# First attention of a conv-attention hybrid: position products regrouped, four unread matmuls per step, low products moved in the order

### What is the reference?

```python
attn = jnp.einsum('bqd,bkd->bqk', q * scale, k)
Rh, Rw = rel_pos_h[coords], rel_pos_w[coords]
rq = q.reshape(Bw * NH, WS, WS, HD)
rel_h = jnp.einsum('bhwc,hkc->bhwk', rq, Rh)      # "position products", table 0: one per row
rel_w = jnp.einsum('bhwc,wkc->bhwk', rq, Rw)      # table 1: one per column
attn = (attn.reshape(..., WS, WS, WS, WS) + rel_h[..., :, None] + rel_w[..., None, :]).reshape(...)
attn = jax.nn.softmax(attn, axis=-1)
out = (attn @ v)...
return out @ proj_w.T + proj_b
```

### What was edited?

The queries for the position products are put in natural order (16x16 per image, not by region) when GpSimd copies them, with three strided copies in place of one. A product then takes one whole row or column of 16 tokens of all 6 image-and-group blocks, 96 columns: 32 products a pass in 8 jobs of 4, in place of 62 in 7. The copies out of PSUM split into two or three regions each. Job 6 now stands with job 5 in step `h == 0`, job 7 in `h == 1`. `weighted_low` moves ahead of the step's job. `max_narrow` gets four matmuls of 196 columns behind its wait, into columns of bank 0 that nothing reads.

```diff
+KEEP = 4
                 def queries(it, m):
-                    pool.tensor_copy(QN[C2:P, m, :], QKH[0:C2, m, :].bitcast(F32)).then_inc(qn_ok.sem, 1)
+                    for token, natural in query_regions():
+                        ins = pool.tensor_copy(natural(QN[C2:P, m, :]), token(QKH[0:C2, m, :].bitcast(F32)))
+                    ins.then_inc(qn_ok.sem, 1)
...
-                for n in (0, 1, 2, 3, 4, 6, 5):
+                for n in range(NJOB):
...
                 def max_narrow(n):
                     h = n % NH
                     mxw_ok.wait(pe, 0, n + 1)
+                    for _ in range(KEEP):
+                        mm(PS[:, 0, KEYS + NAB:512], W[:, 0, 0:P], W[:, 2, 0:512 - KEYS - NAB], start=True, stop=True)
...
                     if 0 <= s < LAST:
                         weighted_high(s)
+                        weighted_low(s)
                     if h == 0:
                         if later(it + 1):
                             positions(it + 1, 5)
+                            positions(it + 1, 6)
                     elif h == 1:
                         if later(it + 1):
-                            positions(it + 1, 6)
+                            positions(it + 1, 7)
...
-                    if 0 <= s < LAST:
-                        weighted_low(s)
                     if n < LAST:
                         max_narrow(n)
...
-POSITION_BANK = (7, 6, 7, 6, 7, 7, 6)
+NJOB = 8
+JOB = 4
+POSITION_BANK = (7, 6, 7, 6, 7, 7, 6, 6)
...
 def position_products(n):
+    for k in range(JOB):
+        x = n % 4 * JOB + k
+        def queries(t, x=x):
+            q = t.rearrange("p g (i r c) -> p (g i) r c", i=2, r=HW)
+            return q[:, :, :, x] if n // 4 else q[:, :, x, :]
+        def out(b, k=k):
+            if n // 4:
+                return b[0:C2, 0:JOB * 6 * HW].rearrange("p (k y r) -> p k y r", k=JOB, r=HW)[:, k, :, :]
+            return b[0:C2, 0:JOB * 6 * HW].rearrange("p (y k c) -> p y k c", k=JOB, c=HW)[:, :, k, :]
+        yield n // 4, x % WS, queries, out
 def position_copies(n):
+    table, first = n // 4, n % 4 * JOB
+    inside = min(WS - first, JOB)
...
+    yield (lambda b: src(b, slice(0, inside), slice(0, WS))), (lambda t: dst(t, 0, QA_W, WS, here, slice(0, WS)))
+    if table:
+        yield (lambda b: src(b, slice(0, inside), slice(WS, HW))), (lambda t: dst(t, OFF_B, PAIR, WS, here, slice(0, EDGE)))
+        if inside < JOB:
+            yield (lambda b: src(b, slice(inside, JOB), slice(0, HW))), (lambda t: dst(t, OFF_A, OFF_B, EDGE, slice(0, EDGE), slice(0, HW)))
...
+def query_regions():
+    for lo, hi, rows, cols in ((0, QA_W, slice(0, WS), slice(0, WS)), (OFF_A, OFF_B, slice(0, HW), slice(WS, HW)),
+                               (OFF_B, PAIR, slice(WS, HW), slice(0, WS))):
...
```

More of the change, by code:

```diff
@@ L377, in store_positions @@
                 def store_positions(it):
-                    for n in (5, 6):
+                    for n in (5, 7):
                         wait_read(sp, POSITION_BANK[n], "positions", it, n)
@@ L481, in queries @@
                     if m == 0:
-                        wait_full(pool, POSITION_BANK[6], "positions", it - 1, 6) if it else None
+                        wait_full(pool, POSITION_BANK[7], "positions", it - 1, 7) if it else None
                     wait_high(pool, bank, "qk", it, m)
@@ L485, in queries @@
                     qn_ok.wait(pool, it, 2 * m)
-                    pool.tensor_copy(QN[C2:P, m, :], QKH[0:C2, m, :].bitcast(F32)).then_inc(qn_ok.sem, 1)
+                    for token, natural in query_regions():
+                        ins = pool.tensor_copy(natural(QN[C2:P, m, :]), token(QKH[0:C2, m, :].bitcast(F32)))
+                    ins.then_inc(qn_ok.sem, 1)
                     qn_ok.wait(pool, it, 2 * m + 1)
                     wait_read(pool, bank, "qk", it, m)
-                    pool.tensor_copy(QN[0:C2, m, :], QKL[0:C2, m, :].bitcast(F32)).then_inc(qn_ok.sem, 1)
+                    for token, natural in query_regions():
+                        ins = pool.tensor_copy(natural(QN[0:C2, m, :]), token(QKL[0:C2, m, :].bitcast(F32)))
+                    ins.then_inc(qn_ok.sem, 1)
                 def gather_sums(n):
@@ L641, in _ @@
                             high_positions(it + 1, 5)
+                            high_positions(it + 1, 6)
                         if first(it - 1):
@@ L645, in _ @@
                         if later(it + 1):
-                            high_positions(it + 1, 6)
+                            high_positions(it + 1, 7)
                     elif h == 3:
@@ L827, in _ @@
                             low_positions(it + 1, 5)
+                            low_positions(it + 1, 6)
                         if first(it - 1):
@@ L831, in _ @@
                         if later(it + 1):
-                            low_positions(it + 1, 6)
+                            low_positions(it + 1, 7)
                     elif h == 3:
@@ L923, in positions @@
                         for k, t in enumerate((BDS, BDH)):
-                            ins = mm(out(PS[:, bank, :]), t[:, table, WS - 1 - w:WS - 1 - w + HD, :].rearrange("p c j -> p (c j)"), queries(QN), start=(k == 0), stop=(k == 1))
+                            ins = mm(out(PS[:, bank, :]), t[:, table, WS - 1 - w:WS - 1 - w + HD, :].rearrange("p c j -> p (c j)"), queries(QN[:, :, :]), start=(k == 0), stop=(k == 1))
                     ins.then_inc(full[bank].sem, 1)
@@ L1144, in bank_jobs @@
             add(7, "positions", it + 1, 5, 1)
+            add(6, "positions", it + 1, 6, 1)
         elif h == 1:
-            add(6, "positions", it + 1, 6, 1)
+            add(6, "positions", it + 1, 7, 1)
         elif h == 2:
@@ L1175, in bank_jobs @@
     return ranks, highs
[L1178 to L1186, removed]
-def position_products(n):
[L1192 to L1203, removed]
@@ L1206, in position_copies @@
-def position_copies(n):
[L1209 to L1222, removed]
+def position_products(n):
+    for k in range(JOB):
[8 more added lines that the diff above has]
+        yield n // 4, x % WS, queries, out
@@ new lines, in position_copies, with src, dst @@
+def position_copies(n):
+    table, first = n // 4, n % 4 * JOB
+    inside = min(WS - first, JOB)
+    def src(b, ks, os):
+        if table:
+            return b[0:C2, 0:JOB * 6 * HW].rearrange("p (k g i r) -> p g i r k", k=JOB, g=NG3, i=2)[:, :, :, os, ks]
+        return b[0:C2, 0:JOB * 6 * HW].rearrange("p (g i k c) -> p g i k c", g=NG3, i=2, k=JOB)[:, :, :, ks, os]
+    def dst(t, lo, hi, width, rows, cols):
+        if table:
+            rows, cols = cols, rows
+        return t[table * C2:(table + 1) * C2, :, lo:hi].rearrange("p g (i r c) -> p g i r c", i=2, c=width)[:, :, :, rows, cols]
+    here = slice(first, first + inside)
+    yield (lambda b: src(b, slice(0, inside), slice(0, WS))), (lambda t: dst(t, 0, QA_W, WS, here, slice(0, WS)))
+    if table:
+        yield (lambda b: src(b, slice(0, inside), slice(WS, HW))), (lambda t: dst(t, OFF_B, PAIR, WS, here, slice(0, EDGE)))
+        if inside < JOB:
+            yield (lambda b: src(b, slice(inside, JOB), slice(0, HW))), (lambda t: dst(t, OFF_A, OFF_B, EDGE, slice(0, EDGE), slice(0, HW)))
+    else:
+        yield (lambda b: src(b, slice(0, JOB), slice(WS, HW))), (lambda t: dst(t, OFF_A, OFF_B, EDGE, slice(first, first + JOB), slice(0, EDGE)))
+        if inside < JOB:
+            yield (lambda b: src(b, slice(inside, JOB), slice(0, WS))), (lambda t: dst(t, OFF_B, PAIR, WS, slice(0, EDGE), slice(0, WS)))
@@ L1225, in diagonal @@
+def query_regions():
+    for lo, hi, rows, cols in ((0, QA_W, slice(0, WS), slice(0, WS)), (OFF_A, OFF_B, slice(0, HW), slice(WS, HW)),
+                               (OFF_B, PAIR, slice(WS, HW), slice(0, WS))):
+        width = cols.stop - cols.start
+        yield (lambda t, lo=lo, hi=hi, width=width: t[:, lo:hi].rearrange("p (i r c) -> p i r c", i=2, c=width)), \
+            (lambda t, rows=rows, cols=cols: t.rearrange("p (i r c) -> p i r c", i=2, r=HW)[:, :, rows, cols])
 def diagonal(v, pitch):
```

### Where does the old version spend its time?

How to read it: one execution, slowest core, us unless ns; L and a number is a source line. 1 busy time by engine, 2 the same in 40 slices (tenths; PEclk the granted TensorE clock), 3 DMA queues, 4 the chain that set the end, 5 groups by cost and what they waited for, 6 DMA issues and landing times. The chain is left out here.

```text
span 1081.5 us, 17372 instructions
## 1 busy us (share of the span) xinstructions
PE 806.0 (75%) x5442; PEld 744.7 (69%) x5443; DVE 563.2 (52%) x1434; ACT 370.8 (34%) x925; POOL 307.2 (28%) x369
## 2 busy tenths in 40 slices
PE   4858788998878556698798798797277679999900
PEld 2747778988767533697697697796176669999800
DVE  6346567576694443455565565455454534444423
ACT  4213556676676402302202202200234434444400
POOL 7103346464474621402102102200265000000065
PEclk9655768798998555886797797795579889999955
DMA  5682533561621040000100100000545321111163
GB/s 185 198 175 89 128 92 84 127 170 37 162 52 32 1 142 0 15 1 7 38 0 4 40 0 3 28 1 30 156 148 196 109 77 56 52 57 55 44 197 102
DMA packets 58435, 83.49 MB, mean 77 GB/s; under 512 B 10904, under 2 KB 48100, under 8 KB 58384
## 3 DMA queue, kind: packets, MB, share of 16 engines
q1 hardware_dynamic: 53632, 71.72, 23.7%
q0 software_dynamic: 4032, 10.23, 3.0%
q10 hardware_dynamic: 720, 0.89, 0.2%
HBM read 47.95 MB, written 34.67 MB: 76 GB/s over the span
## 5 line engine op out<-in xcount | busy, mean ns | idle before, releaser
L1568 ACT ACTIVATE b_XH<-PS 128x256 fp32r<-128x256 f32 x32 | 12.3, 383 | 240.5 <-PE PS L1773 240.5
L2330 POOL DMA_INDIRECT c_YK<-sc_expert_out,c_pos x32 | 33.5, 1047 | 210.4 <-PEq L2313 201.0
L1525 POOL TENSOR_TENSOR b_GLO<-b_G,b_GHI 128x256 fp32r<-128x256 f32 x48 | 34.8, 733 | 199.4 <-ACT b_GHI L1577 199.3
L179 PE MATMUL PS<-c_WG,c_XH 128*128 (+1 forms) x224 | 83.7, 373 | 3.9 <-DVE c_XS L2120 2.4
L2251 PE MATMUL PS<-c_WD,c_HH 128*128 (+1 forms) x336 | 70.2, 287 | 20.8 <-DVE c_HL L2125 20.8
L475 POOL TENSOR_TENSOR a_PL<-a_PF,a_PH 98x240 fp32r<-98x240 f32 x96 | 63.4, 681 | 76.9 <-ACT a_PH L605 64.7
L2251 PEld LDWEIGHTS PS<-c_WD,c_HH 128*128 128x128 f32 x336 | 59.6, 206 | 23.3 <-DVE c_HL L2125 22.5
L2132 DVE TENSOR_TENSOR c_H<-PS,c_SG 128x384 f32<-128x384 f32 x56 | 31.0, 556 | 84.3 <-PE PS L179 83.7
L718 DVE TENSOR_REDUCE a_mxa<-PS 120x1 f32<-120x316 f32 x48 | 23.0, 479 | 75.8 <-PE PS L974 75.5
L179 PE MATMUL PS<-c_WG,c_XS 128*128 (+1 forms) x224 | 61.1, 356 | 0.0
L1773 PE MATMUL PS<-b_ident,b_Z 128*128 128x128 f32 x96 | 23.0, 387 | 47.0 <-DVE b_Z L152 41.8
(11 more groups left out here) (344 smaller groups left out, 2642.4 us busy)
## 6 DMA issues: line engine op xcount, KB each, us to landing
c_rawg<-in_c_gu SPq DMA_DIRECT2D x9, 768.0 KB
a_QA<-sc_rel SPq DMA_DIRECT2D x16, 336.0 KB
c_XT<-sc_sorted SPq DMA_DIRECT2D x56, 96.0 KB, 2.1
sc_expert_out<-c_Y SPq DMA_DIRECT2D x56, 96.0 KB, 1.7
a_QA<-sc_qk SPq DMA_DIRECT2D x16, 288.0 KB
a_KA<-sc_qk SPq DMA_DIRECT2D x16, 288.0 KB
sc_sorted<-z_zeros POOLq DMA_DIRECT2D x4, 960.0 KB, 10.1
sc_qk<-a_QKH SPq DMA_DIRECT2D x4, 768.0 KB, 3.8
```

Of the source, the lines that this page charges most:

```text
L179: ins = nc.tensor.matmul(out, a, b, start=(n == 0), stop=(n == len(terms) - 1 and not more))
L1525: pool.tensor_tensor(GLO[:, m, tokens(u)], G[:, k % 4, :], GHI[:, m, tokens(u)].bitcast(F32), ALU.subtract)\
L2330: pool.indirect_dma_start(YK[k][:, t, :], None, YSd, bass.IndirectOffsetOnAxis(ap=pos[:, t, k:k + 1], axis=0))\
```

### How long did it take before?

| | before |
|---|---|
| median of 3 runs | 1073.52 us (1070.77 to 1080.69) |
| profiled execution, its own time | 1083.29 us |
| its span | 1081.5 us |
| PE busy | 806.0 us (75%), 5442 instructions |
| PEld (weight load) busy | 744.7 us (69%) |
| DVE busy | 563.2 us (52%) |
| ACT busy | 370.8 us (34%) |
| POOL busy | 307.2 us (28%) |
| L924, position products | 248 matmuls by BDS, mean 258 ns, and 248 by BDH |
| L713, wide maxima on VectorE | 48, mean 970 ns |
| L718, narrow maxima on VectorE | 48, mean 479 ns, 75.8 us idle before them, 75.5 of it until TensorE's L974 |

### What was predicted before the run?

In the first attention no engine is full; time hangs on how long TensorE's clock stays down and on the loop of maxima and narrow products. Sum: -17 + 19 + 5 - 23 = -16 us, to 1057 us, range 1034 to 1087.

### Faster or slower?

Change in run time: -1.1%.

The changed kernel takes 1064.82 us, median of 4 runs (1061.59 to 1066.35), against 1073.8 us for the kernel before beside it (4 runs, 1070.77 to 1080.69): ratio 0.9888, 95% interval 0.9849 to 0.9927. By that ratio it is about 1.1% faster. Ratios and averages leave out three slow runs, of the kernel before and of one variant, and a ratio can differ by up to 0.3% from the quotient of the medians printed beside it (here 0.9916).

The account below looks back on a forecast made before the run.

Parts of the forecast that it names:

- The sum: All terms over the whole kernel: -17 + 19 + 5 - 23 = -16 us, to about 1057 us.
- Saved position matmuls: First attention, TensorE: 60 of 124 position matmuls a pass removed, 14 to 27 us over four passes, counted as 17 saved.
- split copies: Copies of the position products, 18 in place of 10 a pass on two engines: 5 us added.
- Unread matmuls: Between VectorE's wide maximum and the narrow products: 192 matmuls, four within 0.40 us, 19 us added over 48 steps.
- The clock: TensorE in the first attention: low products filling part of its waits and unread matmuls raising its busy share give back 23 us.
- TensorE's busy share at the full clock: First attention: 7.2 to 7.7 us in 10 before; the unread matmuls were to raise it to over 8.
- VectorE's drop to 3.9 us busy in 10: First attention at granted clock 0.67 or 0.50: VectorE drops to 3.9 while TensorE fills 8.9 to 9.4 and sets the pace.
- The strongest way to the other side: First attention: the clock still falls, unread matmuls cost 0.8 us in slow steps and buy nothing; about 1087 us.

### Why the prediction came out right, and where a step of it failed

The main cause of the 1.1%: the low-part products were moved ahead of the step's job, which alone made the kernel 1.2% faster (ratio 0.9877, medians 1066.65 against 1077.17 us), and the position products were regrouped into 32 in place of 62 a pass, which alone made it 1.0% faster (0.9899, 1067.2 against 1077.17). The four unread matmuls per step, which were to hold the clock, took part of this back: alone they made the kernel 0.85% slower (1.0085, 1084.42 against 1077.43), and the change without them took 0.9835 of the time before, where the change with them took 0.9888. The intervals of these last two overlap, so their price beside the other parts is not settled as a number. Its sign is: in all four pairs of kernels that differ in the unread matmuls alone, the one that has them has the higher ratio, by 0.5 to 1.0%.

The sum put the gain at 16 us; it was 9 us by the medians and 12 by the ratio.

- *Saved position matmuls, 17 us, less 5 us for the split copies.* The net of 12 us held: 10.9 us by the ratio with the regrouping alone (interval about 4 to 18), and 0.8% as the last part added. The mean clock over the whole executions did not change with it (0.790 with and without). The first pass's products fell from 13.94 us of TensorE to 7.17. The copies cost less than said, as far as busy time in the loop shows it: ScalarE's rose from 166.0 to 167.4 us and VectorE's from 168.4 to 170.6. GpSimd's, for the query copies, rose from 135.4 to 142.5; they had no term.
- *Unread matmuls, 19 us, nearly all on the loop.* The size of one step's price was right: the four cost 0.46 us where 0.40 was read, and VectorE's wait between the wide and the narrow maximum, where TensorE had nothing else to do, grew from 0.51 to 0.96 us, 21.6 us if all 48 steps paid it. That nearly all of it lay on the loop is not shown; only the net, 9.2 us slower by the ratio, was measured.
- *The clock, 23 us back, from the unread matmuls and the moved low products together.* This is the step that failed, in whom it credited. The time at the lower level did fall: in the loops of the two traces from 89 to 29 us (lost share over 0.5, times the length), and averaged over the runs, in whole executions, from 451 to 404 us. But the unread matmuls alone took only 33 us of it by the trace and 16 us by the runs (451 to 435), and the kernel was slower. As a projection's 20 matmuls took 4.58 us at a clock of 0.50 and 2.45 at 1.00 (before, from 375.76 and 335.09 us), 16 us at the lower level can give back at most some 8 us (an estimate), less than the unread matmuls cost. They run only after VectorE's maximum is in, so they leave TensorE's waits ahead of the jobs as they were: ahead of two projections it idled 1.50 and 1.49 us with them alone, 1.48 and 1.49 before. No run shows the term of 23 us; in its place the unread matmuls alone were some 9 us slower and the moved low products alone 13 us faster. TensorE's busy share at the full clock did rise with the unread matmuls alone, to 8.5 us in 10 (the mean of the 12 stretches of 10 us at 1.00 from 100 to 350 us; 7.8 in the nine at 0.99 and 1.00 before). VectorE's drop to 3.9 us busy in 10 was read from one of the two slow stretches, as in the other it was busy 7.5.
- *The low products had no term of their own*; they were named only as filling a part of TensorE's waits. They were as large a part as the position products, 13 us by the ratio 0.9877. The trace shows two ways in which the move acts: the clock (0.83 to 0.87 in the loop; 451 to 436 us at the lower level by the runs), and ScalarE, which had waited 50.0 us for the low products behind the jobs before it could take the sums, and waits 9.4 with the move alone (both from 95 to 345 us). At the same ratio the clock can account for at most some 8 us of the 13 (an estimate). How the gain divides between the two was not tried.
- *The strongest way to the other side, a clock that still falls and 1087 us*, is near what the unread matmuls did alone (1084 us): the clock still left its upper level 12 times in the loop, as before, though it stayed down for less time. The other two parts kept the change from it. With the low products put back, the change gave nothing that could be told from none: 0.9995 of the time before.

So the sum came near in part by luck. Unread matmuls and clock together were put at -4 us, and the unread matmuls with the moved low products did measure 0.9968, some 3 us less (not told from none); but behind it stand a loss of 9 us by the unread matmuls and a gain of 13 us by the moved low products, which had no term.

The separate effects, -1.23, -1.01 and +0.85%, add up to -1.39%, and -1.12% was measured; the two gains together gave 1.65%, not 2.24. That they take away some of the same idle time would explain it, but is not shown: the intervals are as wide as the difference.

The granted clock went between two levels, 0.5 and 1.0; in stretches of 1 us it left the upper one 12 times in the loop before and 5 times after. At the projections the idle just before did not decide it alone. After 1.48 and 1.49 us the kernel before took 4.49 and 3.83 us for the 20 matmuls, most of it at the lower level (mean clock 0.51 and 0.61); with the unread matmuls alone they took 2.45 us, the upper level throughout (1.00), after 1.50 and 1.49 us, and 4.04 (0.58) after 1.37. After the 0.94 us of the changed kernel they took 2.45 (1.00). Nor does the idle of the whole loop tell the two kernels apart: TensorE waited 39 us in 40 pieces over 0.15 us before, and 35 us in 46 after. What lowers the clock is not shown.

### What carries over to other kernels?

Where an engine waits for a job's input or for its bank, look first for work already in its program that is ready and that others wait for, and put it ahead of the wait: here, alone, that shortened the idle ahead of the projection (1.49 to 0.94 us), went with a higher clock in the loop (0.83 to 0.87) and let ScalarE take the sums without its wait of 4.85 us. The unread matmuls, behind the wait that ends the idle, added their time to the step (0.46 us in the changed kernel's timeline), and the higher mean clock did not show that they paid (0.89 for 0.83 in the loop, and 0.85% slower); whether they would pay ahead of the wait was not tried. Where a change has several parts, time each alone and the change without each: here one part hid a loss behind the gain of two others.

### What did the runs show of the hardware that was not expected?

More of the upper clock went with no gain. Averaged over their runs, two of the kernels spent 413 and 417 us at the lower level, where the kernel before spent 451, and were not measurably faster (0.9968 and 0.9995 of its time): the changed kernel with the old position products, and with the low products put back. The regrouped position products alone spent 448 us there and were 1.0% faster. And the kernel before varied from 1067 to 1084 us from run to run, and once took 1092, for a reason that no run shows; those with the higher mean clock were mostly the faster (0.803 at 1067.43 us, 0.781 at 1082.69), so a single trace of this kernel can differ from its median by as much as the change that is studied (9.5 us in the trace before, where the medians differ by 9.0).
